# Counting edges with one-hots made four groups at a time, and the order of GpSimd's and VectorE's side work around it

**Profile.** How to read it: one execution, slowest core, us unless ns; L and a number is a source line. 1 busy time by engine, 2 the same in 40 slices (tenths; PEclk the granted TensorE clock), 3 DMA queues, 4 the chain that set the end, 5 groups by cost and what they waited for, 6 DMA issues and landing times.

```text
span 188.5 us, 3418 instructions
## 1 busy us (share of the span) xinstructions
PE 172.8 (92%) x1184; PEld 121.6 (65%) x1184; DVE 154.5 (82%) x420; ACT 88.1 (47%) x176; POOL 53.4 (28%) x99
## 2 busy tenths in 40 slices
PE   5999999999998995899989998999999999989960
PEld 3656567767676773477666665967777776766830
DVE  4688999999999999989406785894888689988882
ACT  3654375655454563143201342474385168477710
POOL 5581445055071429300001421112121121250000
PEclk9999999999999999799999999999999999999998
DMA  5944983545553363543320000000010110103033
GB/s 153 358 154 171 361 275 59 115 63 135 109 126 51 108 119 55 122 117 68 69 68 0 3 0 2 0 0 3 0 54 0 58 56 2 58 0 109 3 109 109
DMA packets 21564, 16.13 MB, mean 86 GB/s; under 512 B 15383, under 2 KB 16145, under 8 KB 21546
## 3 DMA queue, kind: packets, MB, share of 16 engines
q1 hardware_dynamic: 21342, 15.66, 31.3%
q0 software_dynamic: 96, 0.23, 0.3%
q10 hardware_dynamic: 108, 0.01, 0.0%
HBM read 10.02 MB, written 5.86 MB: 84 GB/s over the span
## 4 chain that ended last, share of the span: by engine, by line
DVE 45%; PE 29%; issue 6%; ACT 6%; DMA 6%; POOL 4%; SPq 1%; DVEq 1%; ACTq 0%
DVE hot_col L920 10%; DVE hot_row L920 10%; PE p_A L547 5%; POOL rstd L376 3%; DVE stats L835 3%; DVE wn_raw L832 3%; DMA wn_raw<-in_w_neigh_t 3%; PE p_S L708 2%; PE p_S L709 2%; DVE g_lo L832 2%; ACT wn_hi L477 2%; DVE x_all L1082 2%; DMA counts<-count_stage 2%; PE p_R L547 2%; DMA adj<-counts 2%
## 5 line engine op out<-in xcount | busy, mean ns | idle before, releaser
L920 DVE TENSOR_TENSOR hot_col<-places,key_col 128x504 f16<-128x504 f16 x55 | 26.7, 486 | 0.0
L920 DVE TENSOR_TENSOR hot_row<-places,key_col 128x480 f16<-128x480 f16 x55 | 26.0, 473 | 0.8 <-PE p_A L607 0.8
L375 POOL TENSOR_SCALAR ve<-squares 125x1 f32<-125x1 f32 x20 | 5.2, 259 | 73.5 <-ACT wn_hi L477 55.2
L607 PEld LDWEIGHTS p_A<-hot_col,hot_row 128*120 128x120 f16 x220 | 15.3, 133 | 6.9 <-DVE hot_col L920 3.2
L708 PE MATMUL p_G<-g_hi,adj 125*125 125x512 f16 x50 | 19.1, 381 | 0.6 <-DMA adj<-counts 0.6
L607 PE MATMUL p_A<-hot_col,hot_row 128*120 128x125 f16 x220 | 16.3, 219 | 3.4 <-DVE hot_col L920 3.0
L708 PE MATMUL p_S<-g_hi,adj 125*125 125x512 f16 x50 | 19.0, 380 | 0.0
L709 PE MATMUL p_S<-g_lo,adj 125*125 125x512 f16 x50 | 19.0, 379 | 0.0
L709 PE MATMUL p_G<-g_lo,adj 125*125 125x512 f16 x50 | 18.9, 379 | 0.0
L477 ACT ACTIVATE wn_hi<-wn_raw,neg_mean 125x512 f32<-125x512 f32 x10 | 7.2, 720 | 23.5 <-DVE neg_mean L829 23.5
L433 ACT ACTIVATE count_stage<-p_A 120x500 f16<-120x500 f32 (+1 forms) x28 | 14.9, 576 | 2.3 <-PE p_A L607 2.3
(11 more groups left out here) (178 smaller groups left out, 433.8 us busy)
## 6 DMA issues: line engine op xcount, KB each, us to landing
counts<-count_stage SPq DMA_DIRECT2D x27, 117.2 KB, 4.0
adj<-counts SPq DMA_DIRECT2D x10, 312.5 KB, 3.6
x_all<-in_x SPq DMA_DIRECT2D x10, 256.0 KB, 7.0
result<-s_all SPq DMA_DIRECT2D x10, 224.0 KB
wn_raw<-in_w_neigh_t SPq DMA_DIRECT2D x4, 256.0 KB, 4.6
ws_raw<-in_w_self_t SPq DMA_DIRECT2D x4, 256.0 KB, 5.7
w_raw<-in_w_t SPq DMA_DIRECT2D x2, 512.0 KB, 7.8
result<-s_all SPq DMA_DIRECT2D x10, 26.0 KB
```

The costliest lines, as they stand in the source:

```text
L607: ins = pe.matmul(p_A[m % 2][0:HOT_ROWS, PART * (g % 4):PART * (g % 4 + 1)], hot_row[:, duo % HOT_SLOTS, at, :], hot_col[:, duo % HOT_SLOT ...
L920: ins = dve.tensor_tensor(hot[:, q, :, :].rearrange("p c (r t) -> p c r t", t=2), places[:, 0:n].rearrange("p (r t) -> p r t", t=2).unsque ...
```

**Timings so far.**

- median of 3 runs: 190.13 us (189.78 to 191.09)
- profiled execution, its own time: 190.38 us
- its span: 188.5 us
- busy TensorE / VectorE / ScalarE / GpSimd: 172.8 / 154.5 / 88.1 / 53.4 us
- chain that ended last, by engine: VectorE 45%, TensorE 29%, ScalarE 6%, DMA 6%, GpSimd 4%
- one-hot instructions (hot_col, hot_row): 55 + 55, 26.7 + 26.0 us busy
- additions of beta on GpSimd (line 371): 10, mean 1.418 us
- low half of w1 or w2 on VectorE: 1.19 us each, of wr 0.39 us
- VectorE's idle time before the degrees (line 1044): 7.0 us
- TensorE's idle time before line 708, for adj: 0.6 us

**Computes.**

```python
h = layernorm(x)
msg = h[dst] @ W_neigh.T + b_neigh
neigh = segment_sum(msg, src, 1250) / maximum(degree(src), 1)[:, None]
y = h + relu(h @ W_self.T + b_self + neigh)
x = x + layernorm(y) * gamma + beta
hn = layernorm(x)
p, idx = top_k(softmax(hn @ router_w.T), 2)      # 64 experts, capacity 512
f = gelu(hn @ w1.T + b1) @ w2.T + b2             # exact gelu
x = x + f * (sum of the p that are within capacity)
```

**Change tried.** One-hots are made by quads, one pair of instructions for four groups, in three slots of twice the size; a quad's counts wait for its whole one-hots. No quad is counted beside the first two tiles and the tenth; four are beside each tile from the third to the ninth. No one-hots are made ahead of the loop over the tiles. GpSimd computes the inverse deviation of a tile and adds beta to that tile once it is normalised, where it was three tiles behind; the additions of the first four tiles follow the deviation of the fourth. The low halves of w1, router and w2 are made after the loop, and TensorE waits for them in route(). The products that count the samples below each bound have 64 columns instead of one.

```diff
--- before.py
+++ after.py
@@ -22,20 +22,21 @@
 STORED = 112
 GROUPS = TILES * PER_TILE
 
-DUOS = GROUPS // 2
 QUADS = -(-GROUPS // 4)
 QUAD_COLS = 4 * PART
-HOT_SLOTS = 6
+QUAD_CHUNKS = 4 * (256 // 128)
+HOT_SLOTS = 3
 STAGE_SLOTS = 4
 
-BEFORE = [0, 0, 1, 2, 1, 2, 1, 2, 2, 1]
-AFTER = [0, 2, 2, 2, 2, 2, 2, 2, 2, 0]
+BEFORE = [0, 0, 2, 2, 2, 2, 2, 2, 2, 0]
+AFTER = [0, 0, 2, 2, 2, 2, 2, 2, 2, 0]
 
 HIDDEN_STEPS = [slice(0, 2 * ROWS)] * (PAIRS - 1) + [slice(0, ROWS), slice(ROWS, 2 * ROWS)]
 
 
 WARM = [4, 3, 2]
 BIAS_ROWS = 24
+FLAG_COLS = 64
 
 ALIGN = 8
 WINDOW = 256
@@ -122,11 +123,11 @@
         n_valid = sb("n_valid", [128, 1])
         missed = sb("missed", [1, 1], i32)
         key_col = sb("key_col", [128, 2, GROUPS, WCHUNKS, 2], f16)
-        hot_row_flat = sb("hot_row", [128, HOT_SLOTS * 2 * WCHUNKS * HOT_ROWS], f16)
-        hot_col_flat = sb("hot_col", [128, HOT_SLOTS * 2 * WCHUNKS * HOT_COLS], f16)
-
-        hot_row = hot_row_flat[:, :].rearrange("p (q c r) -> p q c r", q=HOT_SLOTS, c=2 * WCHUNKS)
-        hot_col = hot_col_flat[:, :].rearrange("p (q c r) -> p q c r", q=HOT_SLOTS, c=2 * WCHUNKS)
+        hot_row_flat = sb("hot_row", [128, HOT_SLOTS * QUAD_CHUNKS * HOT_ROWS], f16)
+        hot_col_flat = sb("hot_col", [128, HOT_SLOTS * QUAD_CHUNKS * HOT_COLS], f16)
+
+        hot_row = hot_row_flat[:, :].rearrange("p (q c r) -> p q c r", q=HOT_SLOTS, c=QUAD_CHUNKS)
+        hot_col = hot_col_flat[:, :].rearrange("p (q c r) -> p q c r", q=HOT_SLOTS, c=QUAD_CHUNKS)
         count_stage = sb("count_stage", [HOT_ROWS, STAGE_SLOTS, QUAD_COLS], f16)
 
         stats = sb("stats", [ROWS, 2, 6])
@@ -364,11 +365,17 @@
             pool.iota(iota[:, :], [[1, N_NODES + 1]], base=0, channel_multiplier=0,
                       allow_small_or_imprecise_dtypes=True).then_inc(const_done, 1)
             pool.wait_ge(affine_in, 32)
-            for t in range(TILES):
-                if t + 3 < TILES:
-                    inv_std(var_done, rstd_done, mv, ve, rstd, t + 3)
+
+            def add_beta(t):
                 pool.wait_ge(h_done, t + 1)
                 pool.tensor_tensor(x_all[:, t, :], x_all[:, t, :], bet[:, :], ALU.add).then_inc(xb_done, 1)
+
+            inv_std(var_done, rstd_done, mv, ve, rstd, 3)
+            for t in range(4):
+                add_beta(t)
+            for t in range(4, TILES):
+                inv_std(var_done, rstd_done, mv, ve, rstd, t)
+                add_beta(t)
 
             def inv_std_of_squares(sq_sem, rstd_sem, squares, v_e, r, i):
                 pool.wait_ge(sq_sem, i + 1)
@@ -599,13 +606,12 @@
 
                 if m >= 2:
                     pe.wait_ge(counts_staged, m - 1)
+                pe.wait_ge(hot_done, m + 1)
                 for g in quad_groups(m):
-                    duo = g // 2
-                    pe.wait_ge(hot_done, duo + 1)
                     for c in range(WCHUNKS):
-                        at = WCHUNKS * (g % 2) + c
+                        at = WCHUNKS * (g % 4) + c
                         ins = pe.matmul(p_A[m % 2][0:HOT_ROWS, PART * (g % 4):PART * (g % 4 + 1)],
-                                        hot_row[:, duo % HOT_SLOTS, at, :], hot_col[:, duo % HOT_SLOTS, at, 0:PART],
+                                        hot_row[:, m % HOT_SLOTS, at, :], hot_col[:, m % HOT_SLOTS, at, 0:PART],
                                         start=(c == 0), stop=(c == WCHUNKS - 1))
                 ins.then_inc(counts_made, 1)
 
@@ -655,7 +661,7 @@
                 if k == SAMPLES // 2:
                     keep_warm(WARM[1])
                 pe.wait_ge(below_done, 1 + k // (SAMPLES // 2))
-                ins = pe.matmul(p_R[0:GROUPS, 0:1], below[:, k, :], ones[:, 0:1], start=(k == 0), stop=(k == SAMPLES - 1))
+                ins = pe.matmul(p_R[0:GROUPS, 0:FLAG_COLS], below[:, k, :], ones[:, 0:FLAG_COLS], start=(k == 0), stop=(k == SAMPLES - 1))
             ins.then_inc(start_counted, 1)
 
             turn_h(0)
@@ -686,7 +692,6 @@
                     pe.wait_ge(n_valid_done, 1)
                     pe.matmul(p_P[0:1, 0:1], n_valid[:, :], onesf[:, :], start=True, stop=True).then_inc(missed_counted, 1)
 
-            pe.wait_ge(w_lo_done, 2 * KC + 3)
             pe.wait_ge(bias_scales_done, 2)
             pe.wait_ge(const_done, 10)
             pe.wait_ge(missed_done, 1)
@@ -721,6 +726,7 @@
 
             def route(j):
                 pe.wait_ge(xT_lo_done, 2 * j + 2)
+                pe.wait_ge(w_lo_done, 2 * KC + 3)
                 if j >= 1:
                     pe.wait_ge(exp_done, j)
                 for u in range(2):
@@ -910,14 +916,15 @@
                 dve.scalar_tensor_tensor(out=next_row, in0=next_row, scalar=0.0, in1=valid, op0=ALU.is_lt,
                                          op1=ALU.mult, accum_out=n_valid[:, :]).then_inc(n_valid_done, 1)
 
-            def one_hots(duo):
-                q = duo % HOT_SLOTS
-                if duo >= HOT_SLOTS:
-                    dve.wait_ge(counts_made, (duo - HOT_SLOTS) // 2 + 1)
-                keys = key_col[:, :, 2 * duo:2 * duo + 2, :, :].rearrange("p k g c t -> p k (g c) t")
+            def one_hots(m):
+                q, groups = m % HOT_SLOTS, quad_groups(m)
+                chunks = WCHUNKS * len(groups)
+                if m >= HOT_SLOTS:
+                    dve.wait_ge(counts_made, m - HOT_SLOTS + 1)
+                keys = key_col[:, :, groups.start:groups.stop, :, :].rearrange("p k g c t -> p k (g c) t")
                 for hot, n, kind in ((hot_row, HOT_ROWS, 0), (hot_col, HOT_COLS, 1)):
-                    shape = [128, 2 * WCHUNKS, n // 2, 2]
-                    ins = dve.tensor_tensor(hot[:, q, :, :].rearrange("p c (r t) -> p c r t", t=2),
+                    shape = [128, chunks, n // 2, 2]
+                    ins = dve.tensor_tensor(hot[:, q, 0:chunks, :].rearrange("p c (r t) -> p c r t", t=2),
                                             places[:, 0:n].rearrange("p (r t) -> p r t", t=2).unsqueeze(1).broadcast_to(shape),
                                             keys[:, kind, :, :].unsqueeze(2).broadcast_to(shape), ALU.is_equal)
                 ins.then_inc(hot_done, 1)
@@ -946,10 +953,7 @@
             turned_low_h(1)
             stats_x(2)
             edge_keys()
-            for duo in range(4):
-                one_hots(duo)
-            stats_x(3)
-            duo = 4
+            m = 0
             for t in range(1, TILES):
                 message_low(t)
                 if t <= 2:
@@ -957,30 +961,31 @@
                 if 2 < t < TILES - 1:
                     turned_low_h(t + 1)
                 if t == 1:
+                    stats_x(3)
+                elif t + 3 < TILES:
+                    stats_x(t + 3)
+                if t == 1:
                     count_valid()
                 if t + 1 < TILES:
-                    for n in range(min(2 * BEFORE[t + 1], DUOS - duo)):
-                        one_hots(duo)
-                        duo += 1
-                if t + 3 < TILES:
-                    stats_x(t + 3)
-                if t == 4:
-                    split_lo(w1_raw[:], w1_hi[:], w1_lo[:], 2 * KC)
-                if t == 5:
-                    split_lo(wr_raw[:], wr_hi[:], wr_lo[:], 2 * KC + 1)
+                    for _ in range(BEFORE[t + 1]):
+                        one_hots(m)
+                        m += 1
+                if t == 1:
+                    stats_x(4)
                 if t == 3:
                     dve.wait_ge(missed_counted, 1)
                     ts(missed[:, :], p_P[0:1, 0:1], -1.0, float(N_EDGES), ALU.mult, ALU.add).then_inc(missed_done, 1)
-                if t == 6:
-                    split_lo(w2_raw[:], w2_hi[:], w2_lo[:], 2 * KC + 2)
                 if t + 1 < TILES:
-                    for _ in range(2 * AFTER[t + 1]):
-                        one_hots(duo)
-                        duo += 1
+                    for _ in range(AFTER[t + 1]):
+                        one_hots(m)
+                        m += 1
                 if t >= TILES - 2:
                     for b in (range(1, 6) if t == TILES - 2 else range(6, SUMMED)):
                         sum_counts(b)
-            assert duo == DUOS
+            assert m == QUADS
+            split_lo(w1_raw[:], w1_hi[:], w1_lo[:], 2 * KC)
+            split_lo(wr_raw[:], wr_hi[:], wr_lo[:], 2 * KC + 1)
+            split_lo(w2_raw[:], w2_hi[:], w2_lo[:], 2 * KC + 2)
             dve.wait_ge(missed_done, 1)
 
             dve.wait_ge(s_done, TILES)
```

**Estimate beforehand.** TensorE's 8.1 us was to bound most tiles. Gains of 3, 1.65, 0.7 and 0.6 us against 1.8 us charged made about 4 us, so 186.1, taken as 186.3 us; range 184.2 to 188.6.

**After the run.** New time over old: 1.024, so slower.

The changed kernel took 195.37 us (median of 4 runs, 193.20 to 196.63) against 189.99 us before in the same series; the ratio is 1.024, with a 95% interval of 1.018 to 1.030. It is slower by 5.4 us. Ratios and their intervals here leave out executions in a second, slower state of the chip (196.63 us was one), so they are not the quotients of the medians. The profiled execution took 195.3 us, its span is 193.5 us.

The account below looks back on a forecast made before the run.

Parts of the forecast that it names:

- the 3.9 us of set-up that was forecast: On VectorE, quads were to save 55 one-hot set-ups of 0.07 us each, about 3.9 us.
- Each addition of beta: Each GpSimd addition of beta that meets a one-hot was estimated to cost VectorE about 1.08 us.
- The burst of additions beside the third tile: Additions of the first four tiles come together at the first quads, none made ahead: 1.8 us charged in the third tile.
- 8.1 was forecast: TensorE's 8.1 us was to bound most tiles, with VectorE needing about 7.7 us at one addition a tile.
- the clock's dip to 0.89 between 75 and 90 us: Granted clock of 0.89 over 15 us in the kernel before; about 1.65 us was to be given back.
- the forecast's terms up to that point: Gains of 3 us (one-hot waits), 1.65 us (clock) and 0.7 us (sixth tile), against 1.8 us charged in the third tile.
- the 0.6 us for the last counts: At the end of counting, 0.6 us less waiting for the last counts, now counted a tile earlier.
- The term of 3 us for waits for one-hots: TensorE's waits for VectorE's one-hots were to go, a gain of 3 us.
- the way to the other side: Burst starves TensorE in third tile, clock falls, VectorE half a microsecond late every tile: 192 us; chance of slower 0.05.
- The flag products: The wider matrix products of flags were to cost nothing visible.

**Why the prediction was wrong.**

The prediction was 186.3 us, faster by about 4 us; the time was 195.37 us, slower by 5.4.

**What held.** The prediction summed savings on VectorE and TensorE, and most of them came. A pair of one-hots for four groups takes 1.16 us of VectorE's stream, where two pairs for two groups took 1.30, which is the 3.9 us of set-up that was forecast. Each addition of beta still lengthens one of them by 1.08 us (1.75 instead of 0.67 us). The Trainium skill, "GPSIMD Engine Reference", section "1. Specifications", says that GpSimd shares SBUF interfaces with VectorE and contends with its instructions that have two SBUF inputs; the trace agrees with 1.08 us a meeting. The burst of additions beside the third tile costs TensorE 0.44 and 1.28 us of waiting, where 1.8 us was charged. With four quads a tile takes 7.87 us, bounded by TensorE, where 8.1 was forecast. The wait of 2.3 us for late one-hots at 76 us is gone, and so is the clock's dip to 0.89 between 75 and 90 us. The neighbour products begin at 89.48 instead of 92.16 us, 2.7 us earlier, where the forecast's terms up to that point (all but the 0.6 us for the last counts) add up to 3.55.

**What did not hold there.** The term of 3 us for waits for one-hots was too large. TensorE waited 3.0 us for them before and 3.2 us after: the late wait of 2.3 us went, but besides the two in the third tile there were now waits of 0.45 and 0.53 us in the fourth and of 0.51 us near 70 us.

**The step that failed.** The prediction gave the count matrix one term: 0.6 us less waiting, because the last quad is counted a tile earlier. It took write and read-back as a latency behind the last count. They are also a loop with a pace of its own. One queue writes the quads and reads the tiles back; before each read it waits until the tile's last write has landed, and every finished quad waits behind it. In the changed kernel that loop takes 6.41 us a tile of counts, while counting, at 7.87 us for four quads, can make a tile of counts in 5.41; and the first read goes out 3 us later (37.13 instead of 34.18). At the old pace of counting the loop had kept up: the last quad, counted at 89.13 us, was written at 90.22. In the changed kernel the last quad was counted at 83.28 us, 5.9 us earlier, and was written at 90.20, no earlier at all. Its write then took 4.49 us instead of 3.62. So the matrix came at 97.68 us, 0.9 us later than before (96.82), while TensorE came 2.7 us earlier.

**What turned no gain into a loss.** TensorE then waited 4.15 us, where it had waited 0.61 us, and its granted clock fell: 0.72 in the stretch from 90 to 105 us, matrix products 0.43 us apart instead of 0.22 until about 106.7 us, that is 1.2 instead of 2.4 GHz. From the tenth tile's first product to the end the changed kernel took 95.8 us, the kernel before 91.7: half clock cost 4.1 us, and the later matrix the other 0.9 us of the 5.0 between the two spans. With 18 dummy products put into the wait, the clock stayed at 1.00, the same stretch took 91.8 us, and the kernel took 191.66 us, 3.7 us less than the changed kernel. Its profiled execution (190.58 us) was as fast as that of the kernel before (190.38); why its median was still 2.0 us above the 189.65 us of the kernel before in that series is not resolved, since the slower executions were not profiled. The prediction had named a fall of the clock as the way to the other side, but in the third tile and by starved one-hots; it came at the end, by a DMA.

**The main cause, shown.** With only the read-back moved two quads later, and all else of the change kept, the queue's waits for landings fell from 35.6 to 4.3 us, the wait for the matrix vanished, and the kernel took 184.51 us, 10.9 us less than the changed kernel and 5.1 less than the kernel before. In the profiles the tenth tile's first product came 6.3 us earlier (91.39 instead of 97.68), and the clock that did not fall saved the 4.1 us. So the order in the queue, together with the faster counting that it could not follow, is the cause; the savings on the engines were real, but could not reach the end of the kernel. The Trainium skill, "DMA: Bandwidth & Descriptors", section "Anatomy of one DMA — SWDGE (gpsimd) path", says that DMA engines do not wait on semaphores: "any semaphore wait happens on the issuing sequencer before dispatch". The queue here is SyncE's, and the trace agrees: its sequencer spent 35.6 us waiting for landings and meanwhile held back writes that were ready.

**What was not it.** With the quads put back to their old places, the kernel took 192.87 us: the matrix came 2.1 us earlier, the products came earlier too, and the wait was still 4.31 us. With eight staging slots instead of four it took 192.19 us, with a wait of 4.26 us; the slots add to the loss (3.2 us) but do not make it, since with four slots and the later read-back ScalarE waited for them 0.2 us in all instead of 13.0. With the old places and with eight slots the clock fell again after the wait. The later read-back in the kernel before changed nothing that the runs can show (190.12 us): there the last count was made so late, at 89.1 us, that one write and one read from it set the end.

**What the profile before could have told.** The queue waited 15.3 us for its own writes, eleven times, and its ten reads went out from 34.18 to 93.92 us, 6.64 us apart on average: a loop running at the pace of the stage. These waits cost nothing there: with the later read-back in the kernel before they fell to 2.5 us, and the time stayed. How fast the loop could go, that profile does not show; that a faster stage would have to take it along, it does. A wait of 0.6 us at its end meant that two chains were level: a gain on one could reach the end only together with a gain on the other.

**Still open.** How the savings on the engines divide among quads, order of beta, late halves and the wider flag products was not tried one by one. The flag products may have a part, which the prediction put at nothing: in the five profiles with the wider ones the first tile's products with W_neigh end 1.3 to 2.2 us earlier than in the kernel before, and 0.5 to 1.4 us of this is left when the third tile is turned (19.17 to 20.03 us instead of 20.55), before either kernel counts a quad.

**What to carry to other kernels.**

When a change speeds up a producer, work out the pace of everything that carries its output, the DMA queue's own waits included; a wait of half a microsecond at the join says that both sides are level, and the gain ends there. A queue that must wait for a write to land before it reads back should have younger, ready writes issued ahead of that wait: here two quads of lag were worth 10.9 us, and nothing in the kernel before, whose last counts came too late for the queue to matter. And a new wait of TensorE can cost more than its length: here 4.15 us of idling were followed by 9 us at half clock.

**What the hardware showed beyond the forecast.**

The clock after the wait: after idling 4.15, 4.31 and 4.26 us (changed kernel, old places of the quads, eight slots) TensorE ran at half clock for about 9, 10 and 7 us, while after 0.61 us (kernel before) and 0.76 us (dummy products in the wait) it went on at full clock from the second product. With eight slots the first product after the wait was still at full pace. In the kernel before, after a wait of 2.29 us that ended at 76.11, the clock was 0.53 from 78 to 81 us.

The flag products at the start, 64 columns wide instead of one, were forecast to cost nothing visible, and no gain was put on them. In all five profiles with 64 columns the first four products with W_neigh took 1.08 us, in both profiles of kernels with one column 1.97 us, that is at half the pace. The widening alone was not tried, so that it is the cause is only argued.
